# Another order for the shared experts of a two-layer mixture model, and two batches of rows loaded before the last residual store

## The edit

In the shared stage each engine's program is put in another order. The first two projections and gates of group 0 go to the front of the stage; the choices of a group are split in two parts, which stand between the gates of the group before; statistics, slots and the two halves of the shared result are interleaved. SyncE loads batches 0 and 1 before it waits for the last group's residual, where it loaded them after all residual stores had landed. The work of the expert bias rows moves from the fifth group to the seventh.

```diff
--- before.py
+++ after.py
@@ -691,7 +691,9 @@
             def token_out(t):
                 sp.dma_start(out_v[t], s_x[:, t % 2]).then_inc(out_st, 16)
 
-            def slots(L):
+            EARLY = 2
+
+            def slots(L, early=False):
 
                 q = lay[L.name]
                 nb = len(x_first[L.name]) + len(x_ring[L.name])
@@ -712,17 +714,25 @@
                     else:
                         sp.wait_ge(lay["a"]["t_done"], L0.tiles)
 
+                def batch_in(m):
+                    if m >= nb:
+                        sp.wait_ge(q["t_done"], HB * (m - len(x_ring[L.name]) + 1) + (0 if L is L0 else 2))
+                        sp.wait_ge(q["ix_ready"], m - len(x_ring[L.name]) + 1)
+                    else:
+                        dispatched_from(m)
+                    groups = sp.value_load(need_w[0:1, m:m + 1], min_val=1, max_val=NG)
+                    sp.wait_ge(q["rows_in"], groups)
+                    sp.dma_start(batch_buffer(L, m), rows[:, m * HB:(m + 1) * HB, :]).then_inc(batch_landed(L, m)[0], 16)
+
+                if early:
+                    sp.wait_ge(need_ready, 1)
+                    for m in range(EARLY):
+                        batch_in(m)
+                    return
                 sp.wait_ge(need_ready, 1 if L is L0 else 2)
                 for m in range(-(-(MIX_STEPS + 1) // HB) + nb - 1 if L is L0 else max(n, max(load_at) + 1)):
-                    if m < n:
-                        if m >= nb:
-                            sp.wait_ge(q["t_done"], HB * (m - len(x_ring[L.name]) + 1) + (0 if L is L0 else 2))
-                            sp.wait_ge(q["ix_ready"], m - len(x_ring[L.name]) + 1)
-                        else:
-                            dispatched_from(m)
-                        groups = sp.value_load(need_w[0:1, m:m + 1], min_val=1, max_val=NG)
-                        sp.wait_ge(q["rows_in"], groups)
-                        sp.dma_start(batch_buffer(L, m), rows[:, m * HB:(m + 1) * HB, :]).then_inc(batch_landed(L, m)[0], 16)
+                    if (EARLY if L is L0 else 0) <= m < n:
+                        batch_in(m)
                     if L is L0:
                         if 2 <= m < 2 + L1.tiles // VT:
                             default_copy1(m - 2)
@@ -772,6 +782,8 @@
                     weights1(weight_parts[1])
 
             for g in range(NG):
+                if g == NG - 1:
+                    slots(L0, True)
                 sp.wait_ge(xs_done, g + 1)
                 cols = slice(g * GT * D, (g + 1) * GT * D)
                 sp.dma_start(x_d[:, cols], x_res[:].rearrange("p t d -> p (t d)")[:, cols]).then_inc(xs_st, 16)
@@ -1089,16 +1101,15 @@
                                       e_xT[:, g % 2, c, :], start=(c == 0), stop=(c == KC - 1))
                 m.then_inc(sh_done, 1)
 
-            def shared_down(g):
+            def shared_down(g, h):
                 pe.wait_ge(sh_h, 3 * g + 5)
                 bank = 4 + 2 * (g % 2)
-                for h in range(2):
-                    for j in (2 * h, 2 * h + 1):
-                        for q, w in enumerate(HSP):
-                            m = pe.matmul(ps[:, bank + h, (j % 2) * D:(j % 2) * D + D],
-                                          e_h[0:w, q, j * P:(j + 1) * P], e_w2[0:w, q, :],
-                                          start=(q == 0), stop=(q == 2))
-                    m.then_inc(sh_z, 1)
+                for j in (2 * h, 2 * h + 1):
+                    for q, w in enumerate(HSP):
+                        m = pe.matmul(ps[:, bank + h, (j % 2) * D:(j % 2) * D + D],
+                                      e_h[0:w, q, j * P:(j + 1) * P], e_w2[0:w, q, :],
+                                      start=(q == 0), stop=(q == 2))
+                m.then_inc(sh_z, 1)
 
             results_back(NG - 2)
             pe.wait_ge(d_in, 16)
@@ -1112,25 +1123,28 @@
             projected(1)
             ranks(L0, 0)
             end_stage(pe, "B")
+            pe.wait_ge(shared_in, 16 * 5)
+            shared_up(0, 0)
+            shared_up(0, 1)
             turned(L0, 1)
             logits(L0, 1, e_g0)
             projected(2)
             ranks(L0, 1)
-            pe.wait_ge(shared_in, 16 * 5)
             for g in range(NG):
-                for q in range(3):
+                for q in range(0 if g else 2, 3):
                     shared_up(g, q)
+                if g + 3 < NG:
+                    projected(g + 3)
                 if g + 2 < NG:
                     turned(L0, g + 2)
-                if g + 3 < NG:
-                    projected(g + 3)
+                shared_down(g, 0)
                 if g + 2 < NG:
                     logits(L0, g + 2, e_g0)
                 if g and g + 1 < NG:
                     ranks(L0, g + 1)
                 if g == NG - 1:
                     experts_of_tiles(L0, 1)
-                shared_down(g)
+                shared_down(g, 1)
             end_stage(pe, "G0")
 
             def experts(L, w_all):
@@ -1473,6 +1487,8 @@
                     act.dma_start(default_rows[i], default_tiles[i % 2]).then_inc(void0_st[g % 2], 16)
 
             voids_in(2)
+            shared_gate(0, 0)
+            shared_gate(0, 1)
             deviations(L0, 1)
             turned(L0, 1)
             exponentials_of(L0, 1)
@@ -1859,11 +1875,10 @@
                 dve.tensor_tensor(r["p"][:], r["p"][:], r["t1"][:].unsqueeze(2).to_broadcast(shape), ALU.mult)
                 dve.drain()
 
-            def first_choices(g):
-
-                r, shape, K = r_l["a"], [P, GT, L0.E], L0.K
+            def first_chosen(g):
+
+                r, shape = r_l["a"], [P, GT, L0.E]
                 ids = h_x[:, g % NB, :, D:D + CHOICES]
-                weights = h_x[:, g % NB, :, D + CHOICES:D + CHOICES + K]
                 shares_of_experts(L0, g)
                 dve.tensor_tensor(r_by[:], r["p"][:], r_gb[:].unsqueeze(1).to_broadcast(shape), ALU.add)
                 dve.drain()
@@ -1875,6 +1890,11 @@
                 dve.drain()
                 dve.tensor_copy(ids, r["idx"][:])
                 dve.drain()
+
+            def first_marked(g):
+
+                r, K = r_l["a"], L0.K
+                weights = h_x[:, g % NB, :, D + CHOICES:D + CHOICES + K]
                 four = [P, GT, K, L0.E]
                 dve.tensor_tensor(hot4[:], r["ie"][:].unsqueeze(1).unsqueeze(1).to_broadcast(four),
                                   h_x[:, g % NB, :, D:D + K].unsqueeze(3).to_broadcast(four), ALU.is_equal)
@@ -2051,13 +2071,15 @@
                 dve.scalar_tensor_tensor(e_h[0:w, q, :], ps[0:w, 5 + 2 * (n % 2), :], e_b[0:w, 3 + q:4 + q],
                                          e_sg[0:w, n % 2, :], ALU.add, ALU.mult).then_inc(sh_h, 1)
 
+            def shared_biased(g, h):
+                dve.wait_ge(sh_z, 2 * g + h + 1)
+                m = dve.tensor_tensor(e_z[:, h, :].rearrange("p (t d) -> p t d", t=2),
+                                      ps[:, 4 + 2 * (g % 2) + h, :].rearrange("p (t d) -> p t d", t=2),
+                                      e_bs2[:].unsqueeze(1).to_broadcast([P, 2, D]), ALU.add)
+                if h:
+                    m.then_inc(sh_zu, 1)
+
             def shared_added(g):
-                for h in range(2):
-                    dve.wait_ge(sh_z, 2 * g + h + 1)
-                    m = dve.tensor_tensor(e_z[:, h, :].rearrange("p (t d) -> p t d", t=2),
-                                          ps[:, 4 + 2 * (g % 2) + h, :].rearrange("p (t d) -> p t d", t=2),
-                                          e_bs2[:].unsqueeze(1).to_broadcast([P, 2, D]), ALU.add)
-                m.then_inc(sh_zu, 1)
                 dve.drain()
                 x_now = group_of(g, x_res)
                 dve.scalar_tensor_tensor(x_now, e_z[:].rearrange("p h d -> p (h d)"), tgate[:, 2:3], x_now,
@@ -2091,40 +2113,49 @@
             normalised(NG - 1, 1, True)
             less_largest(L0, 0)
             dve.wait_ge(gate_in, 32)
-            first_choices(0)
+            first_chosen(0)
+            first_marked(0)
             slots_of(L0, 0)
             end_stage(dve, "B")
             attended(1)
             normalised_rows(L0, 1)
+            dve.wait_ge(shared_in, 16 * 5)
+            shared_gated(0, 0)
+            shared_gated(0, 1)
             less_largest(L0, 1)
-            first_choices(1)
+            first_chosen(1)
+            first_marked(1)
             slots_of(L0, 1)
             attended(2)
             normalised_rows(L0, 2)
-            dve.wait_ge(shared_in, 16 * 5)
             for g in range(NG):
                 if g == NG - 1:
                     groups_needed(L0)
-                for q in range(3):
+                for q in range(0 if g else 2, 3):
                     shared_gated(g, q)
+                    if g and g + 1 < NG and q < 2:
+                        (first_chosen, first_marked)[q](g + 1)
                     if g == NG - 1 and q < 2:
                         for i in range(4 * q, 4 * q + 4):
```

(17 more changed lines are left out.)

## The program it belongs to

```python
scores = xf @ gate_w.T                                   # 16 experts
probs = softmax(scores)
_, idx = top_k(probs + gate_b, 6)
weights = take_along_axis(probs, idx, axis=1)
y = sum over the 6 chosen experts of weights * ((silu(xf @ W1.T + B1) * (xf @ W3.T + B3)) @ W2.T + B2)
z = silu(xf @ ws1.T + bs1) * (xf @ ws3.T + bs3) @ ws2.T + bs2     # shared expert, 352 hidden
x = x + tanh(g_ffn[0]) * (y + z)                         # xf = layernorm(x)
```

## Where the time went without the edit

| | us |
|---|---|
| median of 3 runs | 1920.54 (1920.43 to 1928.81) |
| the profiled execution's own time | 1926.19 |
| its span in the trace | 1924.4 |
| TensorE busy | 1591.1 (83%) |
| VectorE busy | 1076.8 (56%) |
| ScalarE busy | 858.9 (45%) |
| GpSimd busy | 1040.3 (54%) |

### Its profile

The page is one execution under the profiler, slowest core; times in us unless marked ns, Lnnn a source line. Parts: engine busy times, 40 slices in busy tenths (PEclk is TensorE's granted clock), DMA queues, the critical chain, the costliest instruction groups (busy, mean ns, idle before and its releaser), DMA issues.

```text
span 1924.4 us, 35510 instructions
## 1 busy us (share of the span) xinstructions
PE 1591.1 (83%) x9290; PEld 1198.9 (62%) x9290; DVE 1076.8 (56%) x3471; ACT 858.9 (45%) x2039; POOL 1040.3 (54%) x1023
## 2 busy tenths in 40 slices
PE   7988996878669999988898998541389999999982
PEld 3466664545347777666666766321379988888871
DVE  4122335565642234666858667776345577777764
ACT  3421222322115556775675767631145554545440
POOL 6050004577773333335766767667766666666652
PEclk9999997889889999999999999665689999999996
DMA  8927555994357687767785655597466688888884
GB/s 300 282 73 185 146 151 173 363 362 174 134 193 275 224 283 269 240 236 244 277 302 197 213 185 175 207 392 250 160 196 198 198 274 287 290 283 270 274 261 163
DMA packets 246482, 450.23 MB, mean 234 GB/s; under 512 B 92976, under 2 KB 175072, under 8 KB 243680
## 3 DMA queue, kind: packets, MB, share of 16 engines
q1 hardware_dynamic: 170736, 243.03, 39.7%
q0 software_dynamic: 47856, 147.81, 20.8%
q10 hardware_dynamic: 27712, 57.28, 9.1%
HBM read 282.46 MB, written 241.80 MB: 272 GB/s over the span
## 4 chain that ended last, share of the span: by engine, by line
PE 45%; DVE 13%; issue 11%; POOL 10%; DMA 10%; DVEq 5%; ACT 4%; SPq 2%; ACTq 1%; POOLq 0%
PE ps L1237 8%; PE ps L978 7%; PE ps L1247 7%; POOL xs_b L872 6%; PE ps L944 4%; PE ps L1155 3%; POOL y_b L906 3%; DMA h_x<-xs_b 3%; PE ps L1088 3%; DMA s_b<-y_b 2%; PE ps L1172 2%; PE ps L1227 2%; PE ps L1219 2%; PE ps L1098 1%; PE ps L1148 1%
## 5 line engine op out<-in xcount | busy, mean ns | idle before, releaser
L906 POOL DMA_INDIRECT y_b<-h_y,h_ix x314 | 317.5, 1011 | 167.8 <-issue 115.5
L906 POOL DMA_INDIRECT y_a<-h_y,h_ix x208 | 209.9, 1009 | 234.9 <-ACT h_y L1558 192.5
L872 POOL DMA_INDIRECT xs_b<-h_x,slot_of x256 | 257.7, 1006 | 119.0 <-issue 78.6
L1237 PE MATMUL ps<-w_all,h_pair 128*128 x832 | 285.5, 466 | 0.0
L1155 PE MATMUL ps<-w_all,h_xT 128*128 x1280 | 266.9, 332 | 0.1
L872 POOL DMA_INDIRECT xs_a<-h_x,slot_of x192 | 190.9, 995 | 120.2 <-issue 57.5
L1247 PE MATMUL ps<-w_all,h_pair 89*128 (+1 forms) x832 | 222.5, 390 | 28.8 <-ACT h_y L1558 28.7
L1247 PEld LDWEIGHTS ps<-w_all,h_pair 89*128 89x128 f32 (+1 forms) x832 | 159.2, 194 | 94.2 <-issue 44.5
L1502 ACT COPY h_xT<-ps 128x256 f32<-128x256 f32 x320 | 119.1, 372 | 214.4 <-PE ps L1148 213.9
L1155 PEld LDWEIGHTS ps<-w_all,h_xT 128*128 128x128 f32 x1280 | 203.7, 193 | 2.8 <-issue 2.3
L1172 PE MATMUL ps<-w_all,h_hT 96*128 x640 | 195.7, 387 | 4.0 <-issue 2.0
(11 more groups left out here) (280 smaller groups left out, 2735.9 us busy)
## 6 DMA issues: line engine op xcount, KB each, us to landing
xs_b<-void_d SPq DMA_DIRECT2D x40, 1128.0 KB, 8.8
h_x<-xs_b SPq DMA_DIRECT2D x80, 564.0 KB, 5.4
h_c<-y_a ACTq DMA_DIRECT2D x28, 768.0 KB
xs_a<-void_d ACTq DMA_DIRECT2D x16, 1128.0 KB, 13.3
w_all<-in_exp SPq DMA_DIRECT2D x6, 2560.0 KB, 20.0
h_e<-xs_a SPq DMA_DIRECT2D x26, 564.0 KB, 4.7
h_x<-xs_a SPq DMA_DIRECT2D x26, 564.0 KB, 3.9
h_x<-y_b SPq DMA_DIRECT2D x28, 512.0 KB
```

The costliest lines, as they stand in the source:

```text
L872: pool.indirect_dma_start(xs_d[L.name], bass.IndirectOffsetOnAxis(ap=slot_of[:, g * GT + j, k:k + 1], axis=0), h_x[:, g % q["slots"], j, : ...
L906: pool.indirect_dma_start(y_d[L.name], bass.IndirectOffsetOnAxis(ap=h_l[L.name]["ix"][:, i % IX:i % IX + 1], axis=0), result_buffer(L, i), ...
L1237: m = pe.matmul(out_, h_pair[:, i % 2, c * P:(c + 1) * P], w_all0[:, bass.ds(e * L0.W + c * 2 * L0.H, 2 * L0.H)], start=False, stop=(c == ...
```

## Forecast, written ahead of the run

The prediction took the last sends, and the load of tiles 12 to 15 waiting for them, to bound the gain: 1920.5 - 7.3 (room before tile 12) - 1 (sending) = 1912.2 us, range 1902 to 1921 for 8 times in 10.

## Timing with the edit

New time over old: 0.9958, so close to no change.

The changed kernel takes 1914.99 us (median of 15 runs, 1911.56 to 1924.2), the kernel before 1923.62 us (median of 15 runs that include those on record). The ratio is 0.9958, with a 95% interval from 0.9946 to 0.9970: 8.1 us less, between 5.8 and 10.4. The forecast was 8.3 us less; its 1912 us started from the 1920.54 us of the three runs on record.

The account below looks back on a forecast made before the run.

Parts of the forecast that it names:

- The sending sets the end of the gain: Before tile 12: its batch's load waits for the fourth and last groups' sends, so little of 25 to 30 us remains.
- 7.3 us of room before tile 12: Expert stage: batch loaded at about 585.2, TensorE begins tile 12 at 592.51; gain those 7.3 us.
- slower case: 10 us not given back, sending ends at 589, tile 12 at 595 at low clock: 1926 us; chance of slower 0.07.
- The end of the sending, 1 us earlier: GpSimd's sending, hanging on the third group's slots: 1 us in favour.
- The two projections of the first group, put at the front: Shared stage: 7.11 us ahead of group 1's turning delay it about 10 us, given back by the third group.
- 4 to 5 us saved in each of five turns: Shared stage: VectorE makes the next choices between the gates, so TensorE need not stand; 4 to 5 us per group.
- a load of 6.17 us taken out: Expert stage's first load goes ahead of the last residual; with the turns, the stage begins 25 to 30 us earlier.

Follow-up runs that it names:

- other buffers and early slots: Changed kernel with batches 2 and 3 in the first two buffers of h_x and the third group's slots computed at the end of group 0's turn: 0.9887 to kernel before.

## Afterwards

### Why the prediction was right

The forecast was 8.3 us less (1912 us, 1902 to 1921), and 8.1 us less were measured (1914.99 us; 5.8 to 10.4 us less). The mechanism is the one that was forecast; that the number came so close is in part luck, since errors of 1 to 3 us cancelled. The main cause of the outcome: the change lets the expert stage begin 37 us earlier, but its fourth batch of rows (tiles 12 to 15 of that stage) goes into a buffer from which GpSimd still sends, and TensorE stands 15.6 us before tile 12 until the last rows have landed and the batch has been loaded behind them. With other buffers for the third and fourth batch the changed kernel took 1902.24 us, 23 us less than the kernel before, and with room for the first results as well 1892.96 us, 33 us less; the kernel before gained nothing from either.

- *The sending sets the end of the gain.* Shown. Three small copies before the last group's sends delayed these by 6.4 us in the kernel before, which took no longer (ratio 0.9995), and by 9.3 us in the changed kernel, which lost all its gain (ratio 1.0013 to the kernel before). The last rows landed 4.4 and 8.2 us later, counted from the first send.
- *7.3 us of room before tile 12: the load of its batch behind the last landing, and then the time by which TensorE came later still.* Right in kind; the two ends were each off, and cancelled. Tile 12 starts 3.4 us after the landing (three such loads in the kernel before took 3.8 us in the median, from their issue), where the forecast took a load of 6.17 us, so 2.7 us more were gained; then tile 13 follows after 5.6 us, not 2.6, since the clock is at 1.2 GHz after the idle stretch, and 3 us were given back. The forecast had a restart only in its slower case.
- *The end of the sending, 1 us earlier.* It is 2.3 us earlier in the trace, 4.0 counted from the first send. The terms as the trace has them, 7.3 + 2.7 + 2.3 - 3.0, give the 9.4 us (from unrounded times) by which tile 13 starts earlier; 8.5 us are left where the expert part of the fourth step begins.
- *The two projections of the first group, put at the front, delay the turning (transposing) of group 1 by about 10 us, which is given back by the third group.* It starts at 325.29, after 315.87: 9.4 us, or 7.7 counted from the first send. GpSimd waits 1.3 us for the second group, and for the third it starts 4.7 us earlier than before, both counted from the first send. As a whole the head start pays: with these projections and their gates back in their old place the kernel was only 2.9 us faster than before.
- *4 to 5 us saved in each of five turns and a load of 6.17 us taken out, so that the expert stage starts 25 to 30 us earlier.* It starts 37 us earlier. Two turns on end took 60.4 us before and 46.8 us after, 6.8 us each. Of the later ones two saved more, but three little or nothing (the last took 25.9 us, after 19.3), and all seven together saved 26.4 us, little more than the 20 to 25 forecast. The larger miss is the load put ahead: from the last residual addition to the first projection it was 14.6 us before (552.81 to 567.36) and 2.9 after (527.49 to 530.39), 11.7 us less, since the wait for the last residual's store went with it. The error cost nothing, since that part of the gain does not reach the end.

The parts do not add up, for the same reason. The order alone took 9.2 us off, the load ahead alone 4.8 us, both together 8.1 us: either is enough to bring tile 12 up to the arrival of its batch. With other buffers and room for the results, where nothing waits behind them, the load ahead is worth 12 us on top of the order, give or take 7.

Two things stay open. Single executions of one kernel differ by several us, and a trace shows only one of them: with the load ahead alone tile 12 starts 9.7 us earlier, and the two profiled executions differ by 9.5 us, but over all runs the gain is 4.8. Where in the run that variation arises was not shown. Nor was it shown why, with the first projections put back, the shared stage is entered 2.5 us later than with the whole change.

### What to carry to other kernels

When two chains run side by side, read where the faster one next needs something of the slower one, and count the room there: a gain upstream was worth that room here, and little more (37 us upstream, 8.1 at the end). Before polishing the order of a stage further, look at which buffer the next stage's first loads go into and when its last reader lets go of it; here two buffers that were free earlier, and twelve that were idle, took 25 us more off the changed kernel. And test a supposed limit with a small delay put into it in both kernels: free in one, paid in the other, is a plain answer.

### What the runs showed of the hardware that was not expected

TensorE's restart after a wait in the middle of a stage cost some 3 us beside the wait of 15.6 us: 15 matmuls in the first 6 us at a granted clock of 0.50, 32 in the next 6 us at 0.97, so that tile 13 followed after 5.6 us and not 2.6.

And the landing of the last rows took longer where other transfers ran beside the last sends. By the DMA share from 565 to 580 us it took 2.49 us in the changed kernel (share 0.47) and 2.46 in the kernel before (0.66), but 4.84 in the changed kernel with other buffers and early slots (0.76), 6.25 in the one with all the room (0.81), and in the kernel before 8.99 with other buffers (1.03) and 8.86 with all the room (1.05). Shares up to 0.66 so go with some 2.5 us, and the higher ones with more. That the traffic is the cause was not tested: no run changed it alone.
